# Two transformer layers on eight cores: products of split fp32r operands replaced by plain fp32 products, and both halves' MLP placed behind the attention

**Profile.** The page is one execution under the profiler, slowest core; times in us unless marked ns, Lnnn a source line. Parts: engine busy times, 40 slices in busy tenths (PEclk is TensorE's granted clock), DMA queues, the critical chain, the costliest instruction groups (busy, mean ns, idle before and its releaser), DMA issues.

```text
span 413.5 us, 5748 instructions; the slowest of 8 cores (393.0 to 413.5 us)
## 1 busy us (share of the span) xinstructions
PE 314.1 (76%) x2030; PEld 222.5 (54%) x2030; DVE 207.4 (50%) x423; ACT 150.4 (36%) x325; POOL 88.1 (21%) x70
## 2 busy tenths in 40 slices
PE   0485889389997875699579946688877777795897
PEld 0184636265444442376479946556444443573897
DVE  5354106964527747510465762477677535202742
ACT  1323211133436742435512113125677423456030
POOL 5300008806002023100032468008000002000301
PEclk9999656767569986569689986698899757697799
DMA  7840006302200120030000301001000000000000
GB/s 165 240 97 2 0 0 173 115 2 74 66 0 3 46 68 11 1 97 2 0 2 2 101 17 41 0 23 51 2 4 3 1 2 1 2 0 0 6 27 29
DMA packets 11740, 15.22 MB, mean 37 GB/s; under 512 B 3312, under 2 KB 8916, under 8 KB 11712
## 3 DMA queue, kind: packets, MB, share of 16 engines
q1 hardware_dynamic: 11712, 14.85, 12.9%
HBM read 14.12 MB, written 0.59 MB: 36 GB/s over the span
## 4 chain that ended last, share of the span: by engine, by line
PE 51%; issue 23%; DVE 11%; ACT 6%; POOL 4%; DMA 3%; SPq 2%; DVEq 0%; ACTq 0%; POOLq 0%
PE ps L558 15%; PE ps L703 7%; PE ps L685 5%; PE ps L747 5%; PE ps L665 3%; PE ps L612 3%; PE ps L646 2%; PE ps L601 2%; PE ps L559 2%; DVE mx L1047 2%; PE ps L647 2%; PE ps L672 2%; DMA lomask<-low_rows_const 2%; ACT hf L793 1%; DVE mx_part L1054 1%
## 5 line engine op out<-in xcount | busy, mean ns | idle before, releaser
L1047 DVE TENSOR_REDUCE mx<-ps 128x1 f32<-128x512 f32 x128 | 85.6, 686 | 69.2 <-PE ps L665 69.0
L855 ACT ACTIVATE probs<-ps 128x512 f32<-128x512 f32 x128 | 74.9, 593 | 82.4 <-PE ps L685 81.4
L685 PE MATMUL ps<-q_stack,k_stack 56*128 56x256 f32 x256 | 65.7, 362 | 4.6 <-ACT probs L855 4.4
L665 PE MATMUL ps<-k_stack,q_stack 54*128 54x512 f32 x128 | 63.3, 560 | 0.5 <-DVE mx L1047 0.5
L685 PEld LDWEIGHTS ps<-q_stack,k_stack 56*128 56x128 f32 x256 | 41.7, 221 | 34.9 <-issue 33.0
L703 PE MATMUL ps<-probs,v_sb 128*32 128x256 f32 x512 | 44.4, 476 | 1.6 <-ACT probs L855 1.6
L558 PE MATMUL ps<-hpre,w_qkv 128*108 128x256 f32 (+1 forms) x144 | 25.5, 325 | 12.8 <-DVE hpre L1019 12.8
L646 PE MATMUL ps<-qk_hi,sel 128*128 128x256 f32 x64 | 22.4, 367 | 16.0 <-issue 15.5
L558 PE MATMUL ps<-hpost,w_fc 128*128 128x256 f32 x216 | 33.6, 299 | 0.9 <-ACT uf L883 0.9
L747 PE MATMUL ps<-w_fc,hid 128*128 128x288 f32 x216 | 32.6, 311 | 0.2 <-DVE hid L1105 0.2
L672 PE MATMUL ps<-ident,mx_part 128*4 128x128 f32 x64 | 14.2, 309 | 24.0 <-DVE mx_part L1054 20.5
(11 more groups left out here) (127 smaller groups left out, 459.5 us busy)
## 6 DMA issues: line engine op xcount, KB each, us to landing
w_stage<-L_cond_W_fc SPq DMA_DIRECT2D x4, 576.0 KB
w_stage<-L_cond_fc_w SPq DMA_DIRECT2D x4, 576.0 KB
uf<-L_cond_ada_w SPq DMA_DIRECT2D x3, 576.0 KB
probs<-L_cond_W_ada SPq DMA_DIRECT2D x2, 576.0 KB
q_stack<-hid SPq DMA_DIRECT2D x64, 2.0 KB
w_stage<-L_cond_W_qkv SPq DMA_DIRECT2D x2, 432.0 KB
residual<-x SPq DMA_DIRECT2D x2, 288.0 KB, 5.3
uf<-L_cond_W_ada SPq DMA_DIRECT2D x1, 576.0 KB
```

The source lines that it names most:

```text
L665: mm(ps[:, :], q_stack[rows, p, q0:q0 + P], k_stack[rows, p, :], start=True, stop=True).then_inc(done, 1)
L685: last = mm(ps[:, HALF * a:HALF * (a + 1)], k_stack[rows, p, P * kt:P * (kt + 1)], q_stack[rows, p, HALF * h:HALF * (h + 1)], start=True, ...
L855: fn(probs[:, n % 2, t % GROUP, :], ps[:, :], ACT.Exp, scale=SCALE).then_inc(free, 1)
L1047: v.tensor_reduce(mx[:, no % MX_RING, qt, i:i + 1], ps[:, :], AX.X, ALU.max, negate=True).then_inc(free, 1)
```

**Timings so far.**

| | us |
|---|---|
| time, median of 3 (413.84 to 439.38) | 415.29 |
| the profiled execution's own time | 415.27 |
| its span on the slowest core (the others 393.0 to 412.5) | 413.5 |
| TensorE matmul busy | 314.1 (76%) |
| VectorE busy | 207.4 (50%) |
| ScalarE busy | 150.4 (36%) |
| GpSimd busy | 88.1 (21%) |
| mean granted TensorE clock, slowest core | 0.810 |

**Reference program.**

```python
# per layer; 16 heads of 18, MLP of 1152; layer 0 has b_qkv and no LayerNorm weights,
# layer 1 has LayerNorm weights, no q/k/v bias and the exact gelu
ada = silu(c) @ W_ada + b_ada
shift_msa, scale_msa, gate_msa, shift_mlp, scale_mlp, gate_mlp = split(ada, 6)
h = layernorm(x) * (1 + scale_msa) + shift_msa
q, k, v = h @ W_qkv + b_qkv
att = softmax(q @ k.T * 18 ** -0.5)
x = x + gate_msa * ((att @ v) @ W_proj + b_proj)
h = layernorm(x) * (1 + scale_mlp) + shift_mlp
x = x + gate_mlp * (gelu(h @ W_fc1 + b_fc1) @ W_fc2 + b_fc2)
```

**Change tried.** All matmuls take plain fp32 operands and nothing is split. The projection of Q and K reads weights padded to 32 columns per head and writes stacks of four heads at partitions 0, 32, 64 and 96 (19 rows each with the maximum); the selection products, the copies of parts, the low parts and the small transfers of the maximum are gone, and VectorE adds the transposed maximum into the stack. The softmax sums are spread by a product with a constant (`sum`), and GpSimd multiplies by their reciprocal, so the output isn't transposed; `proj` contracts over four padded groups. All weights of both layers are resident and loaded up front. `s1` runs 9 steps ahead in place of 13. The modulation rows of both layers go among the attention steps of layer 0, and projection, LayerNorm, `fc1` and `fc2` of both halves follow the attention.

```diff
-CREP = 2 * P + 3 * TAIL
-KT_TAIL = 3 * TAIL + 2
+KT = TAIL + 1
+KC = 3
...
+PAD = 32
+MXROW = HD
+KS, KM = HD, HD + 1
...
-AHEAD = 13
+AHEAD = 9
...
+QK_UNITS = ((1, 0), (1, 2), (0, 0), (0, 2))
...
+def second_half(layer):
+
+    t = -AHEAD
+    return [(t, ("v", layer, HT)), (t + 1, ("v_out", layer, HT)), (t + 1, ("v", layer, HT + 1)), (t + 2, ("v_out", layer, HT + 1)),
+            (t + 3, ("qk", layer, 1, 1)), (t + 4, ("qk_out", layer, 1, 1)), (t + 6, ("qk", layer, 1, 2)),
+            (t + 7, ("qk_out", layer, 1, 2)), (t + 9, ("qk", layer, 1, 3)), (t + 10, ("qk_out", layer, 1, 3))]
...
+MODULATION = {
+    0: ((1, ("ada_row", 0, 1)), (2, ("ada_t", 0, 1)), (3, ("ada_gate", 0, 2)), (4, ("w_gate", 0, 0)), (6, ("ada_row", 0, 2)),
+        (7, ("ada_t", 0, 2)), (8, ("ada_gate", 0, 5)), (9, ("b2_gate", 0)), (10, ("w_gate", 0, 1)),
+        (17, ("ada_row", 1, 0)), (18, ("ada_t", 1, 0)), (21, ("ada_gate", 1, 2)), (22, ("w_gate", 1, 0)),
+        (25, ("ada_row", 1, 1)), (26, ("ada_t", 1, 1)), (29, ("ada_row", 1, 2)), (30, ("ada_t", 1, 2)),
+        (33, ("ada_gate", 1, 5)), (34, ("b2_gate", 1)), (35, ("w_gate", 1, 1)), (36, ("w_pad", 1))),
+    1: (),
+}
...
+def both_halves(layer):
+
+    more = layer < LAYERS - 1
+    halves = [[HT * h + i for i in range(HT)] for h in range(2)]
+    steps = []
+    for h in range(2):
+        steps += [("proj", layer, tt) for tt in halves[h]] + [("x1", layer, tt) for tt in halves[h]] + ln_steps(1, layer, h)
+        steps += feed_steps(1, layer, h)
+        for u in range(PAIRS):
+            steps.append(("fc1", layer, h, u))
+            if u:
+                steps.append(("fc1_out", layer, h, u - 1))
+        steps.append(("fc1_out", layer, h, PAIRS - 1))
+        for tt in halves[h]:
+            steps += [("fc2", layer, tt), ("x2", layer, tt)]
+    if more:
+        steps += ln_steps(0, layer + 1, 0) + feed_steps(0, layer + 1, 0) + ln_steps(0, layer + 1, 1)
+        steps += qk_steps(layer + 1, 0, (0, 1, 2, 3)) + v_steps(layer + 1, 0)
+        steps += feed_steps(0, layer + 1, 1) + qk_steps(layer + 1, 1, (0,))
+    return steps
+
+
+def schedule():
+    steps = [("ada_c",)] + ln_steps(0, 0, 0) + [("ln_a", 0, 0, 1), ("ada_row", 0, 0), ("ada_t", 0, 0)] + feed_steps(0, 0, 0)
+    steps += [("w_pad", 0), ("ln_b", 0, 0, 1)] + qk_steps(0, 0, (0, 1, 2, 3)) + v_steps(0, 0) + feed_steps(0, 0, 1) + qk_steps(0, 1, (0,))
+    for layer in range(LAYERS):
+        at = attention_steps(layer)
+        for t, step in second_half(layer) + list(MODULATION[layer]):
+            at[t].append(step)
+        steps.append(("attention", layer))
+        for t in range(-AHEAD, NS + 8):
+            steps += at[t]
+        steps.append(("attention_end", layer))
+        steps += both_halves(layer)
+    return steps
+
...
-        w_qkv = sb("w_qkv", (P, 5, 3 * C), F32R)
-        w_proj = sb("w_proj", (P, 5, C), F32R)
-        w_fc1 = sb("w_fc1", (P, 5, FF), F32R)
-        w_fc2 = sb("w_fc2", (P, 2, FT, C), F32R)
-        w_stage = sb("w_stage", (P, W_RING, FF))
-        q_stack = sb("q_stack", (P, HP, TOK), F32R)
-        k_stack = sb("k_stack", (P, HP, TOK), F32R)
-        qk_hi = sb("qk_hi", (P, QK_RING, 2, HALF), F32R)
-        qk_lo = sb("qk_lo", (P, QK_RING, 2, HALF), F32R)
-        sel = sb("sel", (P, 2, 2, 3, P), F32R)
+        w_raw = sb("w_raw", (P, KC, 2 * C))
+        w_v = [sb(f"w_v{n}", (P, KC, C)) for n in range(LAYERS)]
+        w_qk = [sb(f"w_qk{n}", (P, KC, 2, HEADS, PAD)) for n in range(LAYERS)]
+
+        w_proj = [sb(f"w_proj{n}", (P, GROUPS, C)) for n in range(LAYERS)]
+        w_fc1 = [sb(f"w_fc1{n}", (P, KC, FF)) for n in range(LAYERS)]
+        w_fc2 = [sb(f"w_fc2{n}", (P, FT, C)) for n in range(LAYERS)]
+        ada = sb("ada", (P, KC, 6 * C))
+
+        q_stack = sb("q_stack", (P, GROUPS, TOK))
+        k_stack = sb("k_stack", (P, GROUPS, TOK))
...
+            load_x(0)
+            sp.dma_start(ident[:, :], ident_in).then_inc(const_in, 16)
+            load_ada(0, slice(0, 2 * C), ada_in[0])
+            load_qkv(0)
+            load_x(1)
+            load_ada(0, slice(2 * C, 4 * C), ada_in[1])
+            load_ada(0, slice(4 * C, 6 * C), ada_in[2])
+            load_proj(0)
+            for layer in range(LAYERS):
+                sp.dma_start(gate_b2[:, layer, :], W[layer]["b_fc2"].rearrange(row, o=1).to_broadcast([P, C])).then_inc(b2_in, 16)
+            load_fc(0)
+            sp.wait_ge(zeroed, 2)
+            for n, v in enumerate(W[1]["ln"]):
+                sp.dma_start(ln_wb[:, n, 0:2], v[0:2 * P].rearrange("(k p) -> p k", p=P), allow_slow_non_contiguous=True).then_inc(ln_in, 16)
+                sp.dma_start(ln_wb[0:TAIL, n, 2:3], v[2 * P:C].rearrange("(p o) -> p o", o=1)).then_inc(ln_in, 16)
+            taken_out(sp, "ada_row", 0, 2)
+            taken_out(sp, "ada_gate", 0, 5)
+            load_ada(1, slice(0, 6 * C), ada_in[3])
+            load_proj(1)
+            load_qkv(1)
+            load_fc(1)
...
-            pairs = [(0, 0), (1, 1), (2, 0), (3, 1), (0, 2), (1, 3)]
-
-            def split_products(ps, left, right):
-
-                for i, (a, w) in enumerate(pairs):
-                    mm(ps, left(a if left.acts else w), right(w if left.acts else a), start=(i == 0), stop=False)
-                return mm(ps, left(4), right(4), start=False, stop=True)
...
+            def by_weights(ps, w, act):
+
+                for k in range(KC):
+                    r = rows_of(k)
+                    last = mm(ps, w(slice(0, r), k), act[0:r, k, :], start=(k == 0), stop=(k == KC - 1))
+                return last
+
+            def by_tokens(ps, act, tok, w):
+
+                for k in range(KC):
+                    r = rows_of(k)
+                    last = mm(ps, act[0:r, k, tok], w[0:r, k, :], start=(k == 0), stop=(k == KC - 1))
+                return last
...
+                    which, g0 = QK_UNITS[u]
+                    taken_out(pe, "tr_main", 0, layer, h)
+                    taken_out(pe, "tr_tail", 0, layer, h)
+                    pe.wait_ge(h_ones, 1)
+                    pe.wait_ge(bias_row, layer + 1)
+                    pe.wait_ge(pad_act, 1)
+                    pe.wait_ge(pad_pool, 3 * layer + 2)
+                    ps, done = bank_to_fill(pe, *step)
+                    for b in range(2):
+                        heads = slice(GROUP * (g0 + b), GROUP * (g0 + b + 1))
+                        last = by_weights(ps[:, HALF * b:HALF * (b + 1)],
+                                          lambda rows, k: w_qk[layer][rows, k, which, heads, :].rearrange("p j c -> p (j c)"), hact[0])
                     last.then_inc(done, 1)
                 elif kind == "v":
                     layer, tt = args
...
                 elif kind == "s1":
                     layer, s = args
-                    h, p, qt, i = s // 32, s // 4 % HP, s // 2 % 2, s % 2
-                    if s % PER_PAIR == 0:
-                        taken_out(pe, "sel", layer, 0, stack_of(1, p))
-                        taken_out(pe, "sel", layer, 1, stack_of(1, p))
-                        taken_out(pe, "sel", layer, h, stack_of(0, p))
-                    ps, done = bank_to_fill(pe, *step)
-                    rows, q0 = slice(SIDE * i, SIDE * i + KS), HALF * h + P * qt
-                    mm(ps[:, :], q_stack[rows, p, q0:q0 + P], k_stack[rows, p, :], start=True, stop=True).then_inc(done, 1)
+                    h, g, j, qt = s // 32, s // 8 % 4, 2 * (s // 4 % 2) + s % 2, s // 2 % 2
+                    if s % PER_GROUP == 0:
+                        for hh in range(2):
+                            taken_out(pe, "qk", layer, hh, QK_UNITS.index((1, g // 2 * 2)))
+                        taken_out(pe, "qk", layer, h, QK_UNITS.index((0, g // 2 * 2)))
+                    ps, done = bank_to_fill(pe, *step)
+                    rows, q0 = slice(PAD * j, PAD * j + KS), HALF * h + P * qt
+                    mm(ps[:, :], q_stack[rows, g, q0:q0 + P], k_stack[rows, g, :], start=True, stop=True).then_inc(done, 1)
                 elif kind == "mx":
                     layer, m = args
-                    r = pair_no(layer, m) % MX_RING
-                    pe.wait_ge(mx_lo, pair_no(layer, m) + 1)
-                    ps, done = bank_to_fill(pe, *step)
-                    for qt in range(2):
-                        last = tr(ps[0:4, P * qt:P * (qt + 1)], mx_part[:, r, qt, :, :].rearrange("p i a -> p (i a)").bitcast(F32), ident[:, :])
+                    taken_out(pe, "s1", layer, PER_PAIR * m + PER_PAIR - 1)
+                    ps, done = bank_to_fill(pe, *step)
+                    for qt in range(HT):
+                        last = tr(ps[:, P * qt:P * (qt + 1)], mx[:, m % MX_RING, qt, :], ident[:, :])
                     last.then_inc(done, 1)
                 elif kind == "s2":
                     layer, t = args
                     h, g, kk, j = t // 32, t // 8 % 4, t // 4 % 2, t % 4
-                    p, i = 2 * g + j // 2, j % 2
-                    if kk == 0 and i == 0:
```

(150 more changed lines are left out.)

701 lines of the change are left out of this document (165 added, 536 removed).

**After the run.** Run time went up by 75.1%.

The changed kernel takes 726.56 us (median of 4 runs, 721.1 to 729.25); the kernel before, timed beside it, 418.04 us (median of 4, 413.84 to 439.38). In some runs the cores of one die are slower whatever the kernel, and the ratio, 1.751 with a 95% interval of 1.732 to 1.770, leaves these out (420.79 and 439.38 here, 417.91 beside four of the experiments), so that the kernel before stands at 413.84, 415.29 and, beside the other two, 411.67. The forecast was 456 us, 424 to 496: the right direction, and far too small.

A forecast was written before the change was run, and what follows sets the result against it. TensorE was taken to bound the kernel: attention 211, linear products 160, modulation 19, transposes and sums 10, start 21 and LayerNorm idle 35 sum to 456 us, range 424 to 496.

The forecast's parts named there:

- longer plain fp32 products: TensorE's products: work leaves VectorE, ScalarE and GpSimd, but TensorE gets longer products; slower by over 2% had chance 0.82.
- TensorE binds, and its work grows: Whole kernel: TensorE, busy 314 of 413.5 us before, sets the time and is handed longer products.
- The prices of stretches near the full clock: Plain fp32 products on TensorE: 0.52 us measured for 288 columns, so 0.46 for 256 and 0.92 for 512.
- More work and fewer pauses bring clock back: TensorE's clock, mean 0.81 before: how much returns with fewer pauses decides between the middle and top of 424 to 496 us.
- A step of the attention takes 1.65 us: Attention: s1 0.92, s2 0.92 and pv 0.25 us, partly overlapped, make 1.65 us a step, 211 us for 128.
- the forecast's case of full overlap: Attention: s1 and s2 overlap fully, 1.17 us a step, 150 us in all, kernel 395 us; faster by over 2%: 0.10.
- Idle time of 56 us: TensorE idle until 21 us at the start, plus 35 us for five uncovered LayerNorm chains of about 7 us.
- 456 us in all: Whole kernel: the sum of the new kernel's TensorE work and idle time, range 424 to 496 us.

**Why the forecast was right in direction and wrong in size.**

**The main cause.** The change made the kernel slower by 308 us because its TensorE work, though its records leave fewer gaps, runs at half the clock. The granted clock (the share of 2.4 GHz that TensorE is given) is 0.51 in the attention of layer 1 and 0.50 in the first MLP product, `fc1`, while TensorE's records cover 99% and 100% of the time. One run filled two things up with rows and left all else as in the change: the third contraction tile of Q, K, V and `fc1` went over 128 rows, the added ones zero, in place of 33, and the score products `s1` and `s2` over the 64 rows of two heads in place of 18 and 19 (they then sum two heads' scores, so this attention isn't that of the reference). Its clock was 1.00 through the attention of both layers, and it took 502 us instead of 727. That is 224 of the 308 us. The remaining 84 us (91 over the 411.7 us of the kernel before timed beside that run) are what the change costs near the full clock; this is the part that the forecast had in mind, longer plain fp32 products, and it alone gives the right direction. The 84 us are rather too much for it: scores over 64 rows of two heads overlap less, 1.76 us a step where a step with scores over 32 rows took 1.39 at a clock of 1.00. With 1.39 the run would take about 502 - 128 x 0.37 = 455 us, an estimate from these two runs.

**What holds the clock down.** Two things. The first is few contraction rows in the attention: the change contracts the scores over 18 and 19 rows where the kernel before had stacked parts in 54 and 56. Padding each of these products to 32 rows with rows that add nothing to the result, and no other edit, took 93 us off and raised the clock of layer 1's attention from 0.51 to 0.80. In the kernel before, `s1` over 18 instead of 54 rows, without any other edit, dropped that clock from 0.82 to 0.57 and cost 105 to 108 us. The second is exposed weights loads in the linear products: the plain contraction of 289 rows is two tiles of 128 and one of 33, and at each change between them the next product waits for its weights. Half as many changes, by order alone, took 83 us off; in `fc1` the clock rose to 1.00 on the way, after 13 us at 0.50. With the tile filled to 128 rows, so that there is no change, 159 us went; that edit alters rows and pauses together, so how much the 33 rows in themselves do in these stages isn't shown. The kernel before had 98 rows in its last tile, and there 128 and 98 rows followed each other without an exposed load, a 256-column fp32r product of `fc1` every 0.12 us.

The Trainium skill, in "TensorE: Matmul & The Clock Gate", Part 1, What's actually happening, says that the gate follows how busy TensorE has lately been, and calls the low state idle or cold. The trace agrees on the two levels, 1.2 and 2.4 GHz, but here the low state isn't an idle one: it held while TensorE's records covered 28.3 of 28.3 us. What the gate counts as busy, no run shows. The same Part 1, under Seeing it yourself, speaks of a limiter at 13/16 of the clock once three cores of a die run dense products; no trace here records a level other than 0.50 and 1.00, with all eight cores busy.

**Step by step.**

- *TensorE binds, and its work grows.* Right. It was busy for 92% of the span, and VectorE, which takes the maximum of each score tile, waited 258.5 us for it where it had waited 69.0.
- *The prices of stretches near the full clock hold for the new products: 0.46 us for an fp32 product of 256 columns, 0.92 for 512.* This is the step that failed. For the full clock the price was fair: with the tile filled, products of `fc1` started every 0.43 us once the clock was at 1.00. In the change they ran at 0.50 and took 28.4 us for 27 products, 1.05 each.
- *More work and fewer pauses bring clock back, so that the clock only decides between the middle and the top of the range.* Wrong, and the reason for the step above: the sum had no term for a falling clock. Gaps in TensorE's records did fall, from 99.4 to 55.3 us, and the clock fell with them. I carried the kernel before's clock over to products with a third of its rows. The trace of before had the rows in plain sight (54, 56 and 98), but no stretch that varied them.
- *A step of the attention takes 1.65 us, as s1 and s2 overlap in part.* The overlap was better than that: 149.2 us for 64 steps near half the clock are 2.33 us a step, about 1.17 at the full one, close to the forecast's case of full overlap. The kernel before took 1.21 us a step at a clock of 1.00 and 2.28 at 0.50, the change 2.40 at 0.50: at equal clock the steps of both kernels cost nearly the same. With scores over 32 rows it was 106.6 / 64 = 1.67 us at a mean clock of 0.80, which comes near the 1.65 only by chance.
- *Idle time of 56 us: 21 for the start and 35 for five LayerNorm chains that nothing covers.* The total was right, 55.3 us, but in part by luck: until the first product of Q and K, at 20.6 us, TensorE was idle for 15.4 us, the five chains left it idle for about 24, 4.7 to 5.3 each in place of 7, and the rest are short gaps. Placing both halves' MLP behind the attention is not the cause of the slowdown.
- *456 us in all.* For the same kernel near the full clock the measured 502 us are 46 more: TensorE's busy time was 441 us against 400 in the sum. With the estimate of 455 us above, for scores that overlap as those over 32 rows do, the sum was sound for the full clock, and the clock is what it missed.

**What to carry to other kernels.**

Before pricing TensorE work by columns and passes, ask whether the new products will get the clock that the old rows were measured at: compare contraction rows, and look for changes of rows between neighbouring products. In this kernel a short contraction was cheaper when filled with zero rows to the strip of 32, and a short last tile when filled to 128, though not one useful product is added; where the tile wasn't filled, ordering the tiles so that short ones lie side by side helped. And read the granted clock together with durations: ahead of its first recorded change the page's clock isn't a measurement.

**What the runs showed of the hardware.**

- The granted clock can stay at 0.50 while TensorE's records leave no gap: 28.3 of 28.3 us in `fc1`; in the attention of layer 1 it was 0.52 over a window of 70 us with 70 us busy.
- Zero rows raise it: scores over 32 rows, padded, took 633.9 us, over 18 and 19 rows 726.6 us; the clock of layer 1's `s2` stretch was 0.80 against 0.51.
- One short product in a step is enough to lower it: fp32r `s1` over 18 instead of 54 rows, clock of layer 1's `s2` stretch 0.82 to 0.57, 411.7 to 415.3 us against 520.0.
- A change of contraction rows between 128 and 33 exposes weights loads: 0.56 and 0.59 us between products that otherwise follow every 0.427 us at the low clock. One between 128 and 98 does not: 0.12 us between fp32r products at the full clock, with and without it.
- Fp32 products in different strips of 32 rows start within 0.02 us of each other (521.40 and 521.42 us in the change).
